# Issuing attention scores two groups ahead of the transposes, with the evictions two groups behind, in the first two attentions of a decoder kernel

### What is the reference?

```python
# first: x = x + attn(layernorm(x)), causal
scores = jnp.einsum('blhd,bmhd->bhlm', q, k) * scale
causal = jnp.arange(L)[:, None] < jnp.arange(L)[None, :]
scores = jnp.where(causal[None, None, :, :], -jnp.inf, scores)
att = jax.nn.softmax(scores, axis=-1)
out = jnp.einsum('bhlm,bmhd->blhd', att, v)
# second: x = x + xattn(ctx, layernorm(x)), key j allowed where j // 4 <= i
```

### What was edited?

For the first two attentions, TensorE issues the scores of group g+2, not g+1, ahead of the turning of group g. VectorE evicts group g-2, not g-1, after the maxima of group g, and its loop has one more step for that. The third attention stays as it was. No instruction is added, dropped or resized, and no buffer is added.

```diff
-                    for g in range(GROUPS + 1):
+                    for g in range(GROUPS + (1 if n == 2 else 2)):
                         if n == 2:
...
                         else:
                             if g < GROUPS and (n > 0 or g >= 2):
                                 maxima(g)
-                            if g >= 1:
-                                evacuate(g - 1)
+                            if g >= 2:
+                                evacuate(g - 2)
                         if g % QUADS == 2 and g > QUADS:
                             inverse(g // QUADS - 1)
                     inverse(TT - 1)
...
                     pe.wait_ge(sem["q_sb"], KD * (n + 1))
-                    ahead = 3 if n == 2 else 1
+                    ahead = 3 if n == 2 else 2
                     for g in range(GROUPS):
                         if 2 <= g + ahead < GROUPS and (n < 2 or g + ahead > 2):
                             scores(g + ahead)
```

### What does the profiler show before the change?

How to read it: one execution, slowest core, us unless ns; L and a number is a source line. 1 busy time by engine, 2 the same in 40 slices (tenths; PEclk the granted TensorE clock), 3 DMA queues, 4 the chain that set the end, 5 groups by cost and what they waited for, 6 DMA issues and landing times.

```text
span 2859.1 us, 38541 instructions
## 1 busy us (share of the span) xinstructions
PE 2422.2 (85%) x14522; PEld 1327.3 (46%) x14522; DVE 1844.1 (64%) x2493; ACT 1765.5 (62%) x3461; POOL 1051.8 (37%) x813
## 2 busy tenths in 40 slices
PE   4888898889887798988988779898898877989889
PEld 2553545552454354554245435355425543545542
DVE  4575969653457696965345769696534576969643
ACT  2444969568344495956834459595673445959557
POOL 0001838533100192942410019294250002929415
PEclk9999998999899999999989989999998998989999
DMA  6000101003100010100400001010040000101003
GB/s 190 8 1 15 38 23 38 15 8 107 31 8 1 15 45 15 45 8 8 122 17 8 1 16 45 15 45 8 8 122 9 1 1 16 45 16 45 8 23 108
DMA packets 45860, 93.02 MB, mean 33 GB/s; under 512 B 9687, under 2 KB 27486, under 8 KB 45662
## 3 DMA queue, kind: packets, MB, share of 16 engines
q1 hardware_dynamic: 43486, 88.30, 9.9%
q10 hardware_dynamic: 2176, 2.10, 0.2%
HBM read 86.97 MB, written 3.41 MB: 32 GB/s over the span
## 4 chain that ended last, share of the span: by engine, by line
PE 54%; DVE 19%; issue 10%; ACT 10%; POOL 6%; DMA 1%; SPq 0%; DVEq 0%; POOLq 0%; ACTq 0%
PE ps L1474 16%; PE ps L1468 8%; POOL region L496 5%; ACT region L583 4%; PE ps L1290 4%; PE ps L1307 4%; PE ps L1203 4%; DVE region L870 3%; PE ps L1322 3%; PE ps L1190 3%; DVE region L1028 2%; PE ps L1195 2%; PE ps L1231 2%; DVE stats L818 2%; PE ps L1419 1%
## 5 line engine op out<-in xcount | busy, mean ns | idle before, releaser
L453 POOL TENSOR_TENSOR rstd<-var_eps,minus_half 128x2 f32<-128x2 f32 x72 | 53.1, 738 | 1099.9 <-DVE var_eps L829 973.5
L481 POOL TENSOR_TENSOR region<-region 128x512 f32<-128x512 f32 x256 | 327.2, 1287 | 239.6 <-DVE region L1077 233.1
L681 ACT ACTIVATE region<-region,small 128x510 f32<-128x510 f32 x512 | 368.5, 720 | 43.9 <-DVE region L1077 16.5
L1468 PEld LDWEIGHTS ps<-ident,region 128*128 128x128 f32 x1920 | 246.8, 145 | 290.7 <-issue 224.1
L583 ACT ACTIVATE region<-ps,region 128x256 f32<-128x256 f32 (+1 forms) x512 | 222.0, 446 | 198.9 <-DVE region L870 198.9
L689 ACT ACTIVATE region<-region 128x512 f32<-128x512 f32 x480 | 337.1, 707 | 0.3
L1077 DVE TENSOR_TENSOR_SCAN region<-region,ps 128x512 f32<-128x512 f32 x256 | 312.5, 1221 | 24.4 <-ACT region L681 6.3
L1468 PE MATMUL ps<-ident,region 128*128 128x128 f32 x1920 | 296.0, 279 | 37.8 <-ACT region L689 37.8
L723 ACT ACTIVATE region<-ps,small 128x1024 f32<-128x1024 f32 x256 | 271.3, 1111 | 58.9 <-PE ps L1506 58.9
L1307 PE MATMUL ps<-ident,region 128*128 128x128 f32 x1408 | 213.5, 298 | 110.4 <-ACT region L583 60.8
L1474 PE MATMUL ps<-region,ident 128*128 128x512 f32 x512 | 268.7, 610 | 0.0
(11 more groups left out here) (218 smaller groups left out, 4397.3 us busy)
## 6 DMA issues: line engine op xcount, KB each, us to landing
region<-c_dram SPq DMA_DIRECT2D x64, 512.0 KB, 3.7
region<-gates_dram SPq DMA_DIRECT2D x256, 128.0 KB, 2.8
ctx_in<-in_ctx SPq DMA_DIRECT2D x8, 256.0 KB, 3.2
x_in<-in_x SPq DMA_DIRECT2D x8, 256.0 KB, 2.9
w_in<-in_inT SPq DMA_DIRECT2D x2, 1024.0 KB, 6.7
mask_in<-in_mask SPq DMA_DIRECT2D x8, 256.0 KB, 2.8
side<-in_side SPq DMA_DIRECT2D x8, 256.0 KB, 2.7
out<-x ACTq DMA_DIRECT2D x8, 256.0 KB, 2.2
```

What stands on the lines that cost most here:

```text
L481: pool.tensor_tensor(h_of[p % HB], h_of[p % HB], c_bc[n // NC % 2][:, n % NC, :], ALU.mult)\
L681: actv.activation(dA[:, p % 2, :].rearrange("p (g t) -> p g t", g=PAIR)[:, :, 1:], delta[:, m, :].rearrange("p (g t) -> p g t", g=PAIR)[:, ...
L1468: ins = pe.transpose(ps[:, BU_BANK + q % 4, of(0, tt)], buT[n % 2][:, tt, m * P:(m + 1) * P], ident[:])
```

### What were the times without the change?

| quantity | value |
|---|---|
| time before, median of 3 runs (lowest to highest) | 2859.96 us (2859.48 to 2860.77) |
| time of the profiled execution | 2860.91 us |
| span of its trace | 2859.1 us |
| mean granted TensorE clock | 0.942 |
| TensorE matmul busy (PE) | 2422.2 us, 85% |
| VectorE busy (DVE) | 1844.1 us, 64% |
| ScalarE busy (ACT) | 1765.5 us, 62% |
| GpSimd busy (POOL) | 1051.8 us, 37% |

### Did it help?

New time over old: 0.9826, so faster.

| quantity | before | after |
|---|---|---|
| time, median (lowest to highest) | 2860.36 us (2859.48 to 2870.28) | 2810.03 us (2808.25 to 2814.01) |
| span of the trace | 2859.1 us | 2812.2 us |
| mean granted TensorE clock | 0.942 | 0.946 |

The ratio is 0.9826, with a 95% interval of 0.9809 to 0.9842: the changed kernel is 50 us faster. The spans of the two traces differ by 46.9 us.

A forecast was written before the change was run, and what follows sets the result against it. A circle through ScalarE's exponentials was taken to bound each pair at 6.46 us. Gains of 6.5 and 4.5 us a turn over four turns make 44, less clock loss 40: 2820 us, 8 times in 10 between 2801 and 2843.

The forecast's parts named there:

- The circle: Second attention's loop: turning, values, scores, maxima, exponentials set 6.46 us a pair; the change takes turning and values off.
- The second attention's term: Second attention: 0.95 us gained per pair, 7.6 us over eight pairs, counted as 6.5 us a turn.
- TensorE's own work, 5.2 us per pair: Second attention's loop after the change: TensorE's own work is the bound, 6.46 minus about 1.25 us per pair.
- the wait behind the eviction: Second attention's loop: turning of g+1 still waits for the eviction of g, leaving 0.3 us, so 5.5 us a pair.
- start and end: Second attention: the loop's start and end keep some of the 7.6 us, leaving 6.5 us a turn.
- The first attention's term: First attention: TensorE idle 5.95 of 37 us, part of it the start; gain counted as 4.5 us a turn.
- The clock's term: Whole kernel: a little lost to shifted clock phases, taking the gain from 44 to 40 us.
- The forecast's way to the other side: Both attentions: turnings wait 1.21 us more behind eviction and maxima; 64 pairs lose about 0.3 us each, 2880 us; slower 0.07.

### Why was the prediction right in sum and wrong in its terms?

The kernel went from 2860 to 2810 us, inside the forecast range of 2801 to 2843 us and 10 us below the forecast of 2820 us. The main cause of the gain is the order in which TensorE and VectorE issue their work in the loops of the two attentions. At equal clock it accounts for about 33 of the 46.9 us between the two traces. Of the other 14 us or so, most goes with TensorE's granted clock (the share of its full clock at which it ran), where the forecast had expected a small loss. In what follows a group is four heads for 128 queries, two groups make a pair, turning is TensorE's transposing of a group's probabilities, and the kernel goes through all its stages in four turns.

**The circle was named rightly.** The forecast said that a pair of groups was bound by the circle turning, values, scores, maxima, exponentials, and that the change takes turning and values off it. That circle is gone: in the second attention the pair went from 6.46 to 5.69 us, and eight waits of TensorE for exponentials (7.9 us in a turn) vanished. That the order does this, and that both halves of it are needed, was shown by each half alone. With TensorE's order alone the kernel took 2906 us: the maxima then stood behind the eviction, in a circle of 6.57 us per pair, no shorter than before. With VectorE's order alone it took 3271 us: the eviction stood behind maxima whose scores had not been issued, and TensorE idled 2.55 us ahead of each turning. (A lower clock adds to both times, 0.77 to 0.89 in the first attention of the one and about 0.6 in both attentions of the other, so they are not the price of the order alone.) Both are effects of engines that work in program order: what an instruction waits for includes everything ahead of it in its queue. The Trainium skill, page "TensorE: Matmul & The Clock Gate", in the table at its head, says the same of VectorE and ScalarE: strict first in, first out. The first of these runs agrees: VectorE stood idle for 1.29 us until an eviction could start, though the scores for the maxima queued behind it had ended 1.06 us before that.

**The second attention's term was too large: 6.5 us a turn were forecast, 4.04 came** (57.80 to 53.76 us, both at full clock). Two parts of it were mis-sized. The forecast took TensorE's own work, 5.2 us per pair, as the new bound, with 0.3 us for the wait behind the eviction; that wait was about 0.5 us, a pair of 5.69. What it missed is that turning and values stand in the next circle too: even turning 1.00, values 1.01, scores 1.18, maxima 1.14, eviction 1.36 us, each handover between engines included. And the start of the loop cost more: the scores of a third group now stand ahead of the first turning, which comes 7.47 us after the first scores in place of 5.77. So the loop gained 5.7 us and the start took back 1.7; the forecast had 7.6, and 1.1 for start and end.

**The first attention's term came out right: 4.5 us a turn were forecast, 4.27 came by order.** The forecast had no circle behind it, only a share of 5.95 us of TensorE's idle time, so the close fit is partly luck. The comparison needs runs at the same clock. With the second attention alone changed, the first, in its old order, took 54.79 us in the two turns in which it ran at full clock. In the changed kernel it took 50.52 us at full clock.

**The clock's term had the wrong sign.** The forecast took 4 us off the gain for shifted clock phases. Order accounts for 4 x 4.04 + 4 x 4.27 = 33.2 us at full clock, and the traces differ by 46.9. The mean granted clock was 0.942 over 2859.1 us before and 0.946 over 2812.2 us after; as the lower of the two levels is half the higher, that is about 331 and 304 us at the lower one, 27 us less. Half of that, an estimate of what is won if TensorE sets the pace, is 14 us, and 46.9 - 33.2 is 13.7. That is agreement, not proof, and by stage the 13.7 us are three things. The first attention is 28.2 us shorter over four turns, 11.1 more than its order gives, with its clock up from 0.91 or 0.94 to 0.97 or 1.00. The second is 14.5 us shorter, 1.7 less than its order gives, as it ran at 0.97 in the first turn. And the unchanged stages between the second and third attention are 4.2 us shorter, for which the runs show no reason.

Why the first attention's clock rose is open. Dummy matmuls in its idle time, with the old order, raised its clock from 0.91 or 0.94 to 0.97, yet the kernel took 2858.6 us beside 2856.6, as the unchanged second attention fell from 1.00 to 0.97 or 0.98 and took 59.1 to 60.0 us in place of 57.8. With the second attention alone changed the kernel gained 28 us where its order accounts for 16; the first attention, untouched, ran at full clock in two of its turns and at 0.91 and 0.94 in the others. And with the changed kernel's values issued one step later the first attention ran at 0.94 in two turns and took 53.9 us there, where the changed kernel had taken 50.5 at 1.00. So its time at the lower clock changes without a change of its order, and the 11 us are not shown to come from its shorter waits; they may come out otherwise after the next small shift in time.

On this the Trainium skill, page "TensorE: Matmul & The Clock Gate", section "Part 1: The HAM clock gate", says that the window of the monitor behind the clock runs freely and is not reset when a kernel starts, so that the point of a change depends on where in it the first matmul falls. The untouched first attention, which took 54.79, 59.37, 57.91 and 54.79 us in the four turns of one execution, is in keeping with that; no run here shows the monitor itself.

**The forecast's way to the other side did show, but small.** It feared that each turning would wait 1.21 us more for an eviction behind maxima. In the loop the even turnings wait at most 0.60 us, and the last of them, with no scores left for TensorE to issue meanwhile, 1.53 us. That this circle now binds, rather than TensorE's own 5.2 us, is supported by moving the values one step later: the pair fell from 5.69 to 5.58 us and met the next circle (turning, scores, values, odd turning, eviction). A pair with an added mask then had no wait at all, so TensorE's own work is close behind. The whole took 2808 us, but with other clocks in the first attention, so that total says nothing of the pair. A second PSUM set for the turned probabilities should cut that circle; all eight banks are in use, and it was not tried.

So 26 + 18 - 4 = 40 us were forecast for the second attention, the first and the clock, and 16 + 17 + 14 = 47 came by the traces, the 14 being all that order does not explain. The mechanism was right in the main, but that the sum came so close is luck in part: an overrated term and a clock term of the wrong sign offset each other.

### What carries over to other kernels?

When engines work in program order, move both sides of a handover together: a producer issued further ahead gains nothing, or loses, if the consumer's queue still has another wait in front of it. For the new circle write down each step from start to start, handovers included, and the cost of filling the longer pipeline. When a clock that falls and rises is part of the time, compare stretches at the same granted clock, or the effect of the order is read wrong.

### What did the runs show of the hardware?

The same first-attention code took 54.79 us at a granted clock of 1.00 and 59.37 us at 0.91 in one execution: 4.6 us for the clock, all of it in TensorE's busy time (44.74 and 49.32 us), and more than the 4.27 us that its reordering gained. Filling TensorE's idle time in the first attention raised the clock there to 0.97 and left the kernel's time unchanged (ratio 1.001); the second attention, at full clock before, then ran at 0.97 to 0.98 and took 59.1 to 60.0 us in place of 57.80. And where an order made TensorE wait ahead of every group, the clock fell as well: 0.63 granted over an attention, and 113.94 us in place of 57.80 for both together.
